# Wide cross attention's maxima: score banks handed over by two where it was four

### What is the reference?

```python
x = x + _L2_xattn_ref(_layernorm(x, axis=-1), ctx_768, ...)

def _L2_xattn_ref(x, context, w_q, w_k, w_v, w_o, b_o):
    q = (x @ w_q).reshape(B, Sq, HEADS, DIM_HEAD).transpose(0, 2, 1, 3)
    k = (context @ w_k).reshape(B, Skv, HEADS, DIM_HEAD).transpose(0, 2, 1, 3)
    v = (context @ w_v).reshape(B, Skv, HEADS, DIM_HEAD).transpose(0, 2, 1, 3)
    sim = jnp.einsum('bhid,bhjd->bhij', q, k) * SCALE
    attn = jax.nn.softmax(sim, axis=-1)
    out = jnp.einsum('bhij,bhjd->bhid', attn, v)
    out = out.transpose(0, 2, 1, 3).reshape(B, Sq, INNER)
    return out @ w_o + b_o
```

### What was edited?

Each group of four banks is filled and handed over in two pairs. TensorE writes heads 0 and 1 of a group (two matmuls over 128 rows, two over 64), raises a semaphore of its own (`max_front_done`), then writes heads 2 and 3 and raises `max_mm_done` as before. VectorE's one reduction of four banks becomes two of two banks, ScalarE's one copy becomes two, and TensorE waits ahead of each pair for the reader of that pair. The fold still takes a whole copy of four banks. The amount of arithmetic is the same.

```diff
+        max_front_done = sem("max_scores_front_ready")
@@ -783,10 +784,12 @@
 
             def copy(m, s):
 
-                act.wait_ge(max_mm_done, m * 4 + (2 * s + 2))
+                act.wait_ge(max_front_done, m * 4 + (2 * s + 2))
                 if not isinstance(m, int) or m:
                     act.wait_ge(folded, m * 2 + (s - 1))
-                nc.scalar.activation(copies4[:, s, :, :], ps[:, 4:8, 0:CHUNK], ACT.Copy).then_inc(copied, 1)
+                nc.scalar.activation(copies4[:, s, 0:2, :], ps[:, 4:6, 0:CHUNK], ACT.Copy).then_inc(copied, 1)
+                act.wait_ge(max_mm_done, m * 4 + (2 * s + 2))
+                nc.scalar.activation(copies4[:, s, 2:4, :], ps[:, 6:8, 0:CHUNK], ACT.Copy).then_inc(copied, 1)
 
             def chunk(m, u, ahead):
                 for s in range(2):
@@ -852,17 +855,18 @@
             def max_scores(m, u, first):
                 pe.wait_ge(cast_done, m + 1)
                 for g in range(4):
-                    if not (first and g < 2):
-                        pe.wait_ge(copied if g % 2 else max_red_done, m * 2 + g // 2)
-                    for j in range(4):
-                        h = 4 * g + j
-                        nc.tensor.matmul(ps[:, 4 * (g % 2) + j, 0:CHUNK], G1h[:, h * 128:h * 128 + 128], c1b[:, u, :],
-                                         start=True, stop=False)
-                    for j in range(4):
-                        h, r = 4 * g + j, slice(j % 2 * 64, j % 2 * 64 + 64)
-                        last = nc.tensor.matmul(ps[:, 4 * (g % 2) + j, 0:CHUNK], Gr[r, h * 128:h * 128 + 128],
-                                                c2b[r, u, :], start=False, stop=True)
-                    last.then_inc(max_mm_done, 1)
+                    for pair, ready in ((0, max_front_done), (2, max_mm_done)):
+                        if not (first and g < 2):
+                            pe.wait_ge(copied if g % 2 else max_red_done, m * 4 + (2 * (g // 2) - 1 + pair // 2))
+                        for j in (pair, pair + 1):
+                            h = 4 * g + j
+                            nc.tensor.matmul(ps[:, 4 * (g % 2) + j, 0:CHUNK], G1h[:, h * 128:h * 128 + 128],
+                                             c1b[:, u, :], start=True, stop=False)
+                        for j in (pair, pair + 1):
+                            h, r = 4 * g + j, slice(j % 2 * 64, j % 2 * 64 + 64)
+                            last = nc.tensor.matmul(ps[:, 4 * (g % 2) + j, 0:CHUNK], Gr[r, h * 128:h * 128 + 128],
+                                                    c2b[r, u, :], start=False, stop=True)
+                        last.then_inc(ready, 1)
             max_scores(0, 0, True)
             max_scores(1, 1, False)
             with pe.Fori(1, CHUNKS // 2) as i:
@@ -962,14 +966,14 @@
 
             def merge(m, u):
 
-                dve.wait_ge(max_red_done, m * 2 + 2)
+                dve.wait_ge(max_red_done, m * 4 + 4)
                 if not isinstance(m, int) or m:
                     dve.wait_ge(run_done, m)
                 nc.vector.tensor_tensor(runmax[:, :], runmax[:, :], newmax[:, u, :], ALU.max).then_inc(run_done, 1)
 
             def fold(m, s):
 
-                dve.wait_ge(copied, m * 2 + (s + 1))
+                dve.wait_ge(copied, m * 4 + (2 * s + 2))
                 if not isinstance(m, int) or m:
                     dve.wait_ge(folded, m * 2 + (s - 1))
                 nc.vector.tensor_tensor(most4[:, s, :, :], most4[:, s, :, :], copies4[:, s, :, :], ALU.max
@@ -979,9 +983,10 @@
                 if not isinstance(m, int) or m > 1:
                     dve.wait_ge(run_done, m - 1)
                 for s in range(2):
-                    dve.wait_ge(max_mm_done, m * 4 + (2 * s + 1))
-                    nc.vector.tensor_reduce(newmax[:, u, 8 * s:8 * s + 4], ps[:, 0:4, 0:CHUNK], AX, ALU.max
-                                            ).then_inc(max_red_done, 1)
+                    for pair, ready in ((0, max_front_done), (2, max_mm_done)):
+                        dve.wait_ge(ready, m * 4 + (2 * s + 1))
+                        nc.vector.tensor_reduce(newmax[:, u, 8 * s + pair:8 * s + pair + 2],
+                                                ps[:, pair:pair + 2, 0:CHUNK], AX, ALU.max).then_inc(max_red_done, 1)
                     if s == 0 and (not isinstance(m, int) or m):
                         merge(m - 1, 1 - u)
                     if s or not isinstance(m, int) or m:
```

### What does the profiler show before the change?

One profiled execution on the slowest core, in us unless ns is written; L12 is line 12 of the kernel. 1 busy time (PEld: TensorE's weight loads), 2 busy tenths in 40 slices (PEclk: granted clock), 3 DMA queues, 4 the chain that ended last, 5 costly groups with the idle time before them and its releaser, 6 DMA issues.

```text
span 3171.7 us, 56781 instructions
## 1 busy us (share of the span) xinstructions
PE 2455.7 (77%) x21348; PEld 1530.6 (48%) x21348; DVE 1674.6 (53%) x2176; ACT 1626.3 (51%) x1983; POOL 496.7 (16%) x346
## 2 busy tenths in 40 slices
PE   5887996657888502776999999999973777799547
PEld 2333554533366301222777776777762333455326
DVE  6997674368734465887222222222226899200374
ACT  4886893034644000554666665666620777799000
POOL 1320000000000052000333333333300222000000
PEclk8998997679999655998999999999985999899778
DMA  4557883351000243221222222222202454775232
GB/s 161 178 175 179 208 203 88 133 200 47 0 1 0 92 139 101 64 64 49 68 71 71 71 60 79 71 71 71 71 9 106 154 169 139 156 150 126 91 106 81
DMA packets 161851, 322.97 MB, mean 102 GB/s; under 512 B 15936, under 2 KB 101568, under 8 KB 160464
## 3 DMA queue, kind: packets, MB, share of 16 engines
q1 hardware_dynamic: 156624, 304.70, 33.7%
q0 software_dynamic: 5120, 16.78, 1.9%
HBM read 268.30 MB, written 53.12 MB: 101 GB/s over the span
## 4 chain that ended last, share of the span: by engine, by line
PE 58%; DVE 26%; issue 8%; ACT 4%; POOL 2%; DMA 1%; DVEq 1%; ACTq 0%; POOLq 0%; SPq 0%
PE ps L205 26%; PE ps L898 12%; PE ps L523 5%; PE ps L514 5%; DVE big L578 4%; DVE newmax L983 3%; DVE big L588 3%; PE ps L859 2%; PE ps L1498 2%; POOL big L1931 2%; PE ps L194 1%; ACT big L431 1%; PE ps L1198 1%; PE ps L863 1%; PE ps L2172 1%
## 5 line engine op out<-in xcount | busy, mean ns | idle before, releaser
L205 PE MATMUL ps<-big 128*128 128x512 f16 (+6 forms) x3820 | 793.2, 351 | 69.3 <-POOL big L696 49.7
L205 PEld LDWEIGHTS ps<-big 128*128 128x128 f16 (+3 forms) x3820 | 372.1, 109 | 389.9 <-issue 122.2
L1012 DVE TENSOR_TENSOR big<-big 128x1024 f16<-128x1024 f32 x196 | 240.2, 1225 | 587.8 <-ACT big L815 587.8
L898 PE MATMUL ps<-big 128*128 128x193 f16 x4704 | 424.4, 246 | 0.0
L431 ACT ACTIVATE big<-ps 128x1024 f32<-128x1024 f32 x392 | 400.7, 1024 | 42.8 <-PE ps L514 15.8
L898 PEld LDWEIGHTS ps<-big 128*128 128x128 f16 x4704 | 398.1, 97 | 46.8 <-DVE big L1012 0.5
L1036 POOL TENSOR_TENSOR big<-big 128x578 f16<-128x578 f32 x196 | 289.9, 1480 | 789.1 <-ACT big L821 789.1
L814 ACT ACTIVATE big<-ps 128x1024 f16<-128x1024 f32 x196 | 200.8, 1024 | 308.0 <-PE ps L205 308.0
L578 DVE TENSOR_REDUCE big<-ps 128x896 f32 (+1 forms) x224 | 243.3, 1086 | 15.6 <-PE ps L477 11.2
L523 PE MATMUL ps<-big 128*17 128x128 f32 x6272 | 247.1, 275 | 5.1 <-DVE big L640 1.4
L514 PE MATMUL ps<-big 98*128 98x256 f16 x1568 | 238.5, 275 | 2.7 <-ACT big L431 2.7
(11 more groups left out here) (415 smaller groups left out, 2781.4 us busy)
## 6 DMA issues: line engine op xcount, KB each, us to landing
big<-in_ctx_tiles SPq DMA_DIRECT2D x196, 289.0 KB, 2.8
big<-keys_split SPq DMA_DIRECT2D x336, 112.0 KB
values<-big SPq DMA_DIRECT2D x28, 952.0 KB, 6.8
big<-values SPq DMA_DIRECT2D x56, 476.0 KB
keys_split<-big SPq DMA_DIRECT2D x56, 448.0 KB, 3.5
big<-in_ctxT SPq DMA_DIRECT2D x42, 448.0 KB, 6.8
big<-in_ctxR SPq DMA_DIRECT2D x42, 448.0 KB, 5.9
big<-in_l0f_w SPq DMA_DIRECT2D x16, 1024.0 KB, 7.6
```

The source lines that it names most:

```text
L205: last = nc.tensor.matmul(out, a, b, start=(i == 0), stop=(i == len(pairs) - 1))
L898: last = nc.tensor.matmul(ps[:, 4 + j // 2, j % 2 * 193:j % 2 * 193 + 193], part[:, u, j * 128:j * 128 + 128], src[:, 384:577], start=Fals ...
L1012: nc.vector.tensor_tensor(Pl[:, u, :], P[:, u, :], Ph[:, u, :], ALU.subtract).then_inc(lo_done, 1)
```

### What were the times without the change?

| | before |
|---|---|
| device time, median of 3 runs (lowest to highest) | 3181.8 us (3177.67 to 3186.47) |
| the profiled execution's own time | 3173.45 us |
| its span | 3171.7 us |
| this pass: starts of the first and the last of the 56 reductions (L983) | 1280.4 and 1475.8 us |
| stretch 1276 to 1480 us (204 us): TensorE, VectorE, ScalarE busy | 157.85, 175.18, 118.56 us |
| granted TensorE clock from 1290 to 1470 us | 1.00 |
| VectorE waits for L863 on TensorE, 1290 to 1470 us | 24.7 us, 52 times |
| TensorE waits for L983 on VectorE, 1290 to 1470 us | 39.0 us, 51 times |

### What happened to the run time?

Change in run time: -0.81%.

The changed kernel takes 3152.4 us (median of 5 runs, 3149.15 to 3165.27) against 3181.58 us before (5 runs, 3177.67 to 3186.47). The ratio is 0.9919, 95% interval 0.9896 to 0.9942, so it is 0.6 to 1.0% faster: 18 to 33 us. The profiled executions have spans of 3147.5 and 3171.7 us, 24.2 us apart.

The account below looks back on a forecast made before the run. The prediction took the VectorE-TensorE ring, 3.54 us per half, to bound the pass; opened by pairs, likeliest 3.25 us, 0.29 us less, 56 times, saves 16 us. It forecast 3166 us, 8 times in 10 between 3156 and 3181 us.

Parts of the forecast that it names:

- The ring bounds, and the pairs open it: VectorE and TensorE wait for each other, reductions starting 3.54 us apart; with pairs the slower engine's own work sets the pace.
- TensorE refills banks 0 and 1 while VectorE reduces 2 and 3, and those during the fold: With pairs, TensorE refills banks 0 and 1 during VectorE's reduction of 2 and 3, then refills 2 and 3 during the fold.
- VectorE alone needs about 3.1 us per half: VectorE's own work per half: two reductions 2.17 us, fold 1.08 us, instructions starting some 0.08 us early; about 3.1 us.
- TensorE: a pair costs 0.79 us, four 3.15: TensorE's matmuls: a pair 0.37 + 0.19 + 0.22 = 0.79 us, four 3.15 us per half, against 2.70 before.
- the way to the other side: TensorE's doubled 128-row/64-row changes cost 0.23 us each, not 0.11: 4.1 us per half, about 3212 us; chance slower 0.08.
- ScalarE doesn't bind: ScalarE needs two copies of 0.92 us and half of 1.14 us of casts, 2.4 us per half, so doesn't bind.
- So I expect 3.15 to 3.3 us per half, likeliest 3.25: Pace of each half in the changed pass: 0.29 us less, 56 times, 16 us, all on the path.
- The time of 3166 us: Predicted time of the whole changed kernel, 8 times in 10 between 3156 and 3181 us; chance 0.74 faster by over 0.3%.

### Why the prediction's mechanism held in the main and its size did not

The main cause of the measured gain: VectorE and TensorE were locked in a ring, a reduction of four banks (2.02 us) and then their whole refill (1.46 us to the next reduction's start), 3.54 us for each of 56 halves. Handing the banks over by two opens it: the next reduction starts as soon as two banks are refilled, and TensorE's own work, 3.12 us, sets the pace. With pairs between these two engines alone the pass over the context fell by 18.6 us of the change's 24.4; with pairs between TensorE and ScalarE alone it stayed (+0.2 us). The other 5.8 us come from ScalarE's side once VectorE's ring is open.

Step by step:

- **The ring bounds, and the pairs open it.** Right. The wait of TensorE's matmuls for VectorE, 32.8 us from 1290 to 1440 us before, is gone after.
- **TensorE refills banks 0 and 1 while VectorE reduces 2 and 3, and those during the fold.** Not so in the changed kernel. TensorE starts on banks 0 and 1 0.14 us after both reductions have ended, during the fold, and on banks 2 and 3 0.78 us later; VectorE starts on banks 0 and 1 while TensorE still computes 2 and 3. So the overlap comes from handing full banks over early, not from giving empty ones back early. By an estimate from these rows the early hand-over alone is enough: both reductions 2.09 us, 0.06 us to the first matmul (as before), a pair 0.78 us and 0.11 us to the next reduction are 3.04 us, less than TensorE's 3.12. That kernel was not run. The other direction alone, banks given back early but filled by four, made the pass 18.0 us shorter, at 3.22 us per half.
- **VectorE alone needs about 3.1 us per half.** Right: a kernel in which VectorE was busy for 149.97 of 150 us took 3.04 us per half. That counts two reductions of 1.09 us, the fold of 1.08 and half a merge, with each starting some 0.08 us ahead of the recorded end of the one before.
- **TensorE: a pair costs 0.79 us, four 3.15.** Right: 0.78 and 3.12. The extra changes between 128-row and 64-row matmuls cost what was reckoned: with the new order alone, and all four banks still handed over at once, the half took 3.75 us, 0.21 more than before. So the way to the other side, a change that costs 0.23 us, did not come about; it costs 0.10 to 0.12.
- **ScalarE doesn't bind.** Right for the changed kernel, where ScalarE waits 46.0 us for TensorE from 1290 to 1440 us, but the step looked at the wrong thing. It compared ScalarE's busy time, 2.4 us, with the half. What can bind is the ring between ScalarE and TensorE, copy of four banks 1.66 us and refill of about 1.5. With pairs on VectorE's side alone this second ring held the kernel at 3.18 to 3.25 us per half. The pairs on ScalarE's side, which gain nothing by themselves, bring the last 5.8 us of the 24.4 once VectorE's ring is open.
- **"So I expect 3.15 to 3.3 us per half, likeliest 3.25": the step that failed.** The slower engine's own work was 3.15 us by the sum, and the sum was then raised by 0.1 us, for which no row stood. With the rings open nothing was added: TensorE, the slower one, ran its four pairs without a gap, 3.12 us. That it was TensorE is shown by a kernel in which its order for banks 4 to 7 was the old, cheaper one (1.35 in place of 1.56 us), those banks being given back by two but filled by four: its pass was 4.6 us shorter again, at 3.04 us per half. The saving is 0.42 us for each half, not 0.29, so 56 times 0.42 = 23.5 us of the 24.4 in the pass, where 16 us were forecast. The rest, under a microsecond, is the pass's beginning and end.

The time of 3166 us was so 13.6 us above the measured 3152.4, which lies below the stated range of 3156 to 3181. Of the 13.6 us, some 8 are the mis-sized half (24.4 less 16); the others are the difference between the medians' 29.2 us and the pass's 24.4, which the interval of 18 to 33 us covers, and rounding. No trace shows a mechanism for that second part: with the pass sized as measured, 24.4 us off 3182 would have been 3157.6 us, just inside the range, and some 3 us of the rest are the kernel before, whose 20 further runs had medians of 3178.5 and 3178.3 us. The direction was right.

The Trainium skill, Perfetto Trace Analysis, section Optimizing Scalar/DVE Operations, says that where VectorE or ScalarE isn't saturated but leaves bubbles on another engine, breaking up its instructions may let work complete sooner. This case's traces agree: VectorE's two reductions cost 2.09 us where one cost 2.02, and the half is 0.42 us shorter.

### What carries over to other kernels?

Where two engines hand one set of buffers to and fro and neither is full, add up the ring, use plus refill, and compare it with each engine's own work. After a split add the ring up again, for it can still be the longest (3.22 us where the banks came back by two but were filled by four). Where it is shorter than both engines' own work, the larger of those works is the pace, here without a margin on top. Do this for every ring that the same engine serves, not for the slowest alone: the next ring (here ScalarE's, 3.2 us behind one of 3.54) takes over as soon as the first is opened. A split into parts has two directions, full buffers handed over early and empty ones given back early; look at which of the two the new rhythm uses. A split that makes the producer change its mode of work more often has a price (here 0.22 us for each group of four banks), and giving buffers back in parts without filling them in parts avoids it: where that was done for ScalarE's banks and pairs kept for VectorE's, the pass took 4.6 us less than in the change.

### What did the runs show of the hardware?

TensorE's granted clock was low when the pass began in both kernels (0.54 before and 0.59 after, from 1276 to 1280 us, behind 5.55 us in which TensorE was idle) and reached 1.00 in the next 2 us. In the kernel before it then fell once more, where the changed kernel kept it. Windows of the kernel before, and then of the changed one (columns: length; PE, PEld, DVE, ACT, POOL busy, with instructions; granted clock; DMA share and GB/s):

```profile
1280.00:1282.00 2.00, 0.59 (x5) 0.12 (x4) 1.97 (x2) 1.36 (x1) 0.00 (x0) 1.00 0.00 0
1282.00:1284.00 2.00, 1.53 (x8) 0.44 (x8) 0.41 (x1) 0.30 (x1) 0.00 (x0) 0.77 0.00 0
1284.00:1286.00 2.00, 2.00 (x10) 0.44 (x6) 1.51 (x1) 0.00 (x0) 0.00 (x0) 0.50 0.00 0
```

```profile
1280.00:1282.00 2.00, 1.29 (x7) 0.31 (x7) 2.00 (x3) 1.43 (x2) 0.00 (x0) 1.00 0.00 0
1282.00:1284.00 2.00, 2.00 (x10) 0.53 (x10) 1.98 (x2) 0.33 (x1) 0.00 (x0) 1.00 0.00 0
1284.00:1286.00 2.00, 2.00 (x12) 0.62 (x12) 1.86 (x2) 2.00 (x4) 0.00 (x0) 1.00 0.00 0
```

Before, TensorE was busy for 0.59 of 2 us while it waited for the first reduction, and then ran at 0.50, 1.2 GHz, from 1284 to 1286 us; after, it was busy for 1.29 of those 2 us and stayed at 1.00, 2.4 GHz. The first two reductions were 4.10 us apart before (1280.39 and 1284.49 us). From 1290 us on both kernels ran at 1.00, so the clock has no part in the steady pace. The kernel with pairs between TensorE and ScalarE alone had the same second fall (0.63 and then 0.52, from 1282.49 to 1286.49 us), the one with TensorE's order of pairs alone had none. How much of the last microsecond of the gain this explains was not tested.
